# A two-expert-layer and attention kernel: shared items after all picks, routing spread over attention's slots

### Which function is being tuned?

```python
x = x + recurrence(layernorm(x))          # gated linear recurrence
x = x + moe(layernorm(x))                 # expert layer, first time
x = x + attention(layernorm(x))           # 16 heads of 16, causal, q, k and v of length one
x = x + moe(layernorm(x))                 # the same weights, second time

def moe(x):                               # 2048 tokens, 16 experts, hidden size 176
    shared = silu(x @ sw1) @ sw2
    scores = sigmoid(x @ gate_w.T)        # 4 groups of 4 experts
    group_scores = sum of the 2 best of each group
    masked = scores, kept in the 2 best groups only
    tw, ti = top_k(masked, 2)             # the picks: two experts a token
    tw = tw / (tw.sum() + 1e-20)
    return shared + sum over the two picks of tw * (silu(x @ w1[e]) @ w2[e])
```

### Which lines change?

In both expert layers, the plan is gone: all fresh sequences are normalized and gated first, then all picks and slots are found, and then the steps run without a break from 0 on; the tables come at step 4 (first layer) or 3 (second) instead of 8 or 6, with the weights of the picks among them. TensorE has nothing to do between the last gates and the first step except the rank matmuls. The attention weights are loaded and split into two float32r parts within the first layer. The read-back of the first layer's expert rows and their sums move into attention: four tiles ahead of its slots, then two tiles in each of slots 0 to 5. The second layer's routing of sequences 0 to 2 is spread: layernorm from slots 60, 88 and 115, one tile a slot, picks from slot 126. Of twelve tiles' sends, six stay in attention's slots 132 to 137 and six go to the second layer.

```diff
+        wqkv = [sb(f"wqkv{i}", [P, KD, 3 * D], F32R) for i in range(2)]
+        q_in, q_hi, q_lo = (sem(n) for n in ("q_in", "q_hi", "q_lo"))
+        SENT = 6
...
-        def moments_rows(dve, b):
-            for t in range(b * TT, (b + 1) * TT):
+        def moments_rows(dve, tiles):
+            for t in tiles:
                 ins = dve.bn_stats(mstats[:, t, :], x_all[:, t, :])
             ins.then_inc(m_self, 1)
             dve.wait_ge(m_self, count_dve.next("self"))
-            for t in range(b * TT, (b + 1) * TT):
+            for t in tiles:
                 dve.bn_aggr(mmv[:, t, :], mstats[:, t, :]).then_inc(m_ln, 1)
...
-        def normal_rows(act, turn, b):
+        def normal_rows(act, turn, b, tiles):
             act.wait_ge(m_rstd, turn * B + b + 1)
-            for t in range(b * TT, (b + 1) * TT):
+            for t in tiles:
                 act.activation(xm[:, t, 0:D], x_all[:, t, :], ACT.Identity, bias=mnb[:, t:t + 1], scale=mrstd[:, t:t + 1]).then_inc(m_xn, 1)
...
+        def chain_of_picks(dve, turn, g):
+            first = count_dve.n["self"]
+            route_groups(dve, turn, g)
+            route_experts(dve, turn, g)
+            route_ranks(dve, turn, g)
+            picks[turn, g] = range(first + 1, count_dve.n["self"] + 1)
+
+        def gather_sp(sp, turn, t, gy):
+            if t >= NGAT:
+                sp.wait_ge(m_comb, TOPK * (turn * NT + t - NGAT + 1))
+            sp.dma_start(gy[t % NGAT], ydst[t * TOPK * P:(t + 1) * TOPK * P, :].rearrange("(p k) d -> p k d", k=TOPK)).then_inc(m_gat[t % NGAT], 16)
+
+        def combine_dve(dve, turn, t, gy):
+            dve.wait_ge(m_gat[t % NGAT], 16 * (turn * (NT // NGAT) + t // NGAT + 1))
+            for k in range(TOPK):
+                dve.scalar_tensor_tensor(out=x_all[:, t, :], in0=gy[t % NGAT][:, k, :], scalar=wtop[k][:, t:t + 1],
+                                         in1=x_all[:, t, :], op0=ALU.mult, op1=ALU.add).then_inc(m_comb, 1)
+                if k == 0:
+                    dve.wait_ge(m_comb, TOPK * (turn * NT + t) + 1)
...
             dve.tensor_tensor(exc, inc, tk, ALU.subtract).then_inc(m_route, 1)
+
+        def route_weights(dve, turn, g):
+            link = linked(dve)
+            mine, n = tiles_of(turn, g)
             link(dve.tensor_tensor(wsum[:, mine], top[0][:, mine], top[1][:, mine], ALU.add))
             link(dve.tensor_scalar(wsum[:, mine], wsum[:, mine], TOP_EPS, None, ALU.add))
             link(dve.reciprocal(wsum[:, mine], wsum[:, mine]))
...
-                gy = [sbm(f"gy{i}", [P, TOPK, D]) for i in range(NGAT)]
+                if last:
+                    gy = [sbm(f"gy{i}", [P, TOPK, D])[:, :, :] for i in range(NGAT)]
+                else:
+                    stage_q = sbm("stage_q", [P, KD, 3 * D])
...
-                def order(rows, gates, groups, experts, ranks, rank, step):
-                    if turn == 0:
-                        for b in (0, 1):
-                            rows(b)
-                            gates(b)
-                        plan = ((groups, 0), 0, (experts, 0), 1, (ranks, 0), 2, (rank, 0), 3, (rows, 2), (gates, 2), 4, (rows, 3),
-                                (gates, 3), 5, (groups, 1), 6, (experts, 1), 7, (ranks, 1), (rank, 1))
-                        first = 8
-                    else:
-                        plan = ((rows, 3), 0, 1, (gates, 3), 2, (groups, 1), 3, (experts, 1), 4, (ranks, 1), (rank, 1), 5)
-                        first = 6
-                    for what in plan:
-                        if isinstance(what, int):
-                            step(what)
-                        else:
-                            what[0](what[1])
-                    for s in range(first, NI + 3):
-                        step(s)
-
-                first_tables = 8 if turn == 0 else 6
-
-                def none(*_):
-                    return None
+                late = [tiles_of(turn, g)[0] for g in range(2)]
+                late = [range(late[0].start if turn == 0 else SENT, late[0].stop), range(late[1].start, late[1].stop)]
+                s_tab = 4 if turn == 0 else 3
...
+                        if turn == 0:
+                            for kk in range(KD):
+                                sp.dma_start(stage_q[:, kk, :], w_qkv[kk * P:(kk + 1) * P, :]).then_inc(q_in, 16)
...
-                        for t in range(NT):
-                            if t >= NGAT:
-                                sp.wait_ge(m_comb, TOPK * (turn * NT + t - NGAT + 1))
-                            sp.dma_start(gy[t % NGAT][:, :, :], ydst[t * TOPK * P:(t + 1) * TOPK * P, :].rearrange("(p k) d -> p k d", k=TOPK)).then_inc(m_gat[t % NGAT], 16)
                         if last:
+                            for t in range(NT):
+                                gather_sp(sp, turn, t, gy)
...
-                        for g in new_groups:
-                            mine = tiles_of(turn, g)[0]
-                            send_pool(pool, turn, g, range(mine.start, mine.stop))
+                        for g in range(2):
+                            send_pool(pool, turn, g, late[g])
+                        if turn == 0:
+                            pool.wait_ge(q_hi, 1)
+                            pool.tensor_tensor(wqkv[1][:, :, :], stage_q[:, :, :], wqkv[0][:, :, :].bitcast(F32), ALU.subtract).then_inc(q_lo, 1)
...
-                        def step(s):
+                        for b in fresh:
+                            normal_rows(act, turn, b, tiles_in(b))
+                            gates_act(act, turn, b, bG)
+                        if turn == 0:
+                            act.wait_ge(q_in, 16 * KD)
+                            act.activation(wqkv[0][:, :, :], stage_q[:, :, :], ACT.Copy).then_inc(q_hi, 1)
+                        for s in range(NI + 3):
...
-                            dve.tensor_copy(tail[:, :], total[:, :]).then_inc(m_last, 1)
+                            for g in new_groups:
+                                route_weights(dve, turn, g)
...
-                        def step(s):
+                        for b in fresh:
+                            moments_rows(dve, tiles_in(b))
+                        for g in new_groups:
+                            chain_of_picks(dve, turn, g)
+                            slots_dve(dve, turn, g, bR)
+                        dve.tensor_copy(tail[:, :], base[1][:, :]).then_inc(m_last, 1)
+                        for s in range(NI + 3):
                             p = s - NSH
-                            if s == first_tables:
+                            if s == s_tab:
                                 tables()
...
-                        order(lambda b: moments_rows(dve, b), none, lambda g: route_groups(dve, turn, g),
-                              lambda g: route_experts(dve, turn, g), lambda g: route_ranks(dve, turn, g),
-                              lambda g: slots_dve(dve, turn, g, bR), step)
-
-                        dve.wait_ge(m_add, NSH * (turn + 1))
-                        for t in range(NT):
-                            dve.wait_ge(m_gat[t % NGAT], 16 * (turn * (NT // NGAT) + t // NGAT + 1))
-                            for k in range(TOPK):
-                                dve.scalar_tensor_tensor(out=x_all[:, t, :], in0=gy[t % NGAT][:, k, :], scalar=wtop[k][:, t:t + 1],
-                                                         in1=x_all[:, t, :], op0=ALU.mult, op1=ALU.add).then_inc(m_comb, 1)
-                                if k == 0:
-                                    dve.wait_ge(m_comb, TOPK * (turn * NT + t) + 1)
+                        if last:
+                            dve.wait_ge(m_add, NSH * (turn + 1))
+                            for t in range(NT):
+                                combine_dve(dve, turn, t, gy)
...
-                        def step(s):
+                        for b in fresh:
+                            gates_pe(pe, turn, b, bG)
+                        for g in new_groups:
+                            rank_pe(pe, turn, g, bR)
+                        for s in range(NI + 3):
...
-                stage_q = pball[:, :, :].rearrange("p i c -> p (i c)")[:, 0:KD * 3 * D].rearrange("p (k c) -> p k c", k=KD)
+                gy = [pball[:, i, :].rearrange("p (k d) -> p k d", k=TOPK) for i in range(NGAT)]
...
-                F_LN = [112, 114, 117]
-                F_NORM = [g + 1 for g in F_LN]
-                F_X = [[g + 2, g + 3] for g in F_LN]
-                F_GATE = [g + 4 for g in F_LN]
-                F_GROUP, F_EXPERT, F_RANKS, F_RANK = 122, 123, 124, 126
-                F_SEND = [127 + t for t in range(3 * TT)]
+                F_LN = [60, 88, 115]
+                F_NORM = [g + TT for g in F_LN]
+                F_X = [[g + TT + 2, g + TT + 3] for g in F_LN]
+                F_GATE = [g + TT + 4 for g in F_LN]
+                F_GROUP, F_EXPERT, F_RANKS, F_RANK, F_WEIGHTS = 126, 127, 128, 129, 131
+                F_SEND = [132 + t for t in range(SENT)]
 
```

(45 more changed lines are left out.)

### Where does the old version spend its time?

One profiled execution on the slowest core, in us unless ns is written; L12 is line 12 of the kernel. 1 busy time (PEld: TensorE's weight loads), 2 busy tenths in 40 slices (PEclk: granted clock), 3 DMA queues, 4 the chain that ended last, 5 costly groups with the idle time before them and its releaser, 6 DMA issues. The chain is left out here.

```text
span 962.4 us, 13305 instructions
## 1 busy us (share of the span) xinstructions
PE 679.6 (71%) x4036; PEld 509.5 (53%) x4036; DVE 511.6 (53%) x1316; ACT 346.2 (36%) x687; POOL 303.1 (31%) x571
## 2 busy tenths in 40 slices
PE   0944836464099991357889988989896828699980
PEld 0733625353099991335545545545463317699970
DVE  4765581518254444547577677667626115654435
ACT  1751833110034430222455555555543410134430
POOL 2203000043514552434234243144210640234550
PEclk9966975657599996656799999999957667799995
DMA  6001006011544426244442443343000244344327
GB/s 232 1 0 44 1 17 112 0 45 65 172 131 140 133 72 213 80 130 141 157 145 97 140 163 122 114 144 110 3 1 1 84 103 82 104 122 143 111 77 272
DMA packets 76335, 96.78 MB, mean 101 GB/s; under 512 B 6668, under 2 KB 66284, under 8 KB 76012
## 3 DMA queue, kind: packets, MB, share of 16 engines
q1 hardware_dynamic: 33228, 38.97, 14.6%
q10 hardware_dynamic: 35360, 35.93, 11.4%
q0 software_dynamic: 7680, 21.05, 6.2%
HBM read 34.61 MB, written 61.18 MB: 100 GB/s over the span
## 5 line engine op out<-in xcount | busy, mean ns | idle before, releaser
L1455 DVE TENSOR_REDUCE nmx<-bank 128x1 f32<-128x512 f32 (+3 forms) x176 | 104.7, 637 | 68.4 <-PE bank L1147 58.9
L785 POOL DMA_INDIRECT ydst<-yo_m,idb_m x96 | 92.1, 959 | 133.0 <-ACT yo_m L811 117.2
L965 PE MATMUL bank<-w2m_m,uT_m 88*128 (+1 forms) x512 | 126.3, 392 | 0.0
L1278 ACT ACTIVATE pball<-bank 128x384 f32<-128x384 f32 (+1 forms) x192 | 90.5, 523 | 95.4 <-PE bank L1171 95.4
L873 DVE SCALAR_TENSOR_TENSOR uu_m<-th_m,bank 128x352 f32<-128x352 f32 x64 | 33.3, 521 | 139.1 <-ACT th_m L805 138.8
L965 PEld LDWEIGHTS bank<-w2m_m,uT_m 88*128 88x128 f32 x512 | 96.5, 199 | 11.7
L666 POOL DMA_INDIRECT xreg<-xnm,slot x64 | 63.1, 986 | 75.5 <-DVE slot L659 57.3
L935 PE MATMUL bank<-w1m,xgt_m 128*128 x384 | 65.2, 313 | 0.0
L1141 PE MATMUL bank<-kT,qT 64*128 64x128 f32 (+3 forms) x256 | 53.5, 447 | 14.2 <-DVE nmx L1455 14.0
L1168 PE MATMUL bank<-qT,kT 64*128 64x128 f32 (+3 forms) x256 | 58.0, 449 | 3.6 <-ACT pball L1278 3.6
L935 PEld LDWEIGHTS bank<-w1m,xgt_m 128*128 128x128 f32 x384 | 57.6, 190 | 0.1
(11 more groups left out here) (243 smaller groups left out, 1408.6 us busy)
## 6 DMA issues: line engine op xcount, KB each, us to landing
xreg<-zrow ACTq DMA_DIRECT2D x34, 1032.0 KB, 5.4
xg_m<-xreg SPq DMA_DIRECT2D x96, 129.0 KB, 2.1
gy_m<-ydst SPq DMA_DIRECT2D x32, 256.0 KB, 4.3
w2m_m<-w SPq DMA_DIRECT2D x2, 2816.0 KB
w1m<-w SPq DMA_DIRECT2D x2, 1496.0 KB, 10.6
xreg<-zrow SPq DMA_DIRECT2D x16, 129.0 KB, 2.9
x_all<-x SPq DMA_DIRECT2D x4, 512.0 KB, 6.2
out<-x_all SPq DMA_DIRECT2D x4, 512.0 KB, 4.3
```

The costliest lines, as they stand in the source:

```text
L785: pool.indirect_dma_start(out=ydst, out_offset=bass.IndirectOffsetOnAxis(ap=idb[p % NID][:, i:i + 1].bitcast(U32), axis=0), in_=yo[p % NY] ...
L965: ins = pe.matmul(eY[i % 2][:, k * D:(k + 1) * D], uT[i % 2][:, k, m, :], w2f[:, cols], start=(m == 0), stop=(m == 1))
L1278: act.activation(pb[v % 2 * HG + 2 * pair_ + k][:, 0:w], SB[n % 3][:, 0:w], ACT.Exp).then_inc(c_p, 1)
L1455: dve.tensor_reduce(nmx[u % 2][:, h % 2, h // 2:h // 2 + nh, qt], XB[k % 2][:, 0:nh * (qt + 1) * P].rearrange("p (h w) -> p h w", h=nh), A ...
```

### How long did it take before?

| what | value |
|---|---|
| time, median of 3 runs | 963.58 us (963.29 to 964.4) |
| the profiled execution: time, span | 964.14 us, 962.4 us |
| busy: TensorE, VectorE, ScalarE, GpSimd | 679.6, 511.6, 346.2, 303.1 us |
| mean granted TensorE clock, share of full speed | 0.809 |
| row sends on GpSimd, 64 | 63.1 us, 0.986 us each |
| one group of weighted sums on VectorE, late in the second layer | 0.89 us for two instructions |
| L935, four matmuls of an expert step (first product), late in the second layer | 1.20 us |
| L965, eight matmuls of an expert step (second product): at 829 to 835 us, later | 3.41 us, 1.73 us |
| tables on VectorE, second layer, first read of the tiles to the next item's copy | 820.04 to 829.34 us |
| PEclk in windows of 10 us, 480 to 700 us (attention) | 1.00, in five of 22 0.83 to 0.87 |

### What happened to the run time?

The edit saved 3.6% of the run time.

| | before | after |
|---|---|---|
| time, median of 4 runs each | 963.43 us (960.73 to 964.4) | 926.62 us (923.85 to 935.06) |
| ratio, 95% interval | | 0.9637 (0.9572 to 0.9702) |
| the profiled execution: time, span | 964.14, 962.4 us | 923.85, 922.1 us |
| mean granted TensorE clock | 0.809 | 0.819 |
| busy TensorE, VectorE, ScalarE, GpSimd | 679.6, 511.6, 346.2, 303.1 us | 669.0, 514.8, 345.4, 303.2 us |

The kernel became about 37 us faster, and the engines do almost the same work: what went is waiting. The starts of the same pieces in the two profiled executions say where; the execution after is the fastest of its four, so that the stretches add up to 40 us and not to 37. A unit is one half of the heads of one sequence, so attention has eight, and a unit starts with its first q, k, v product.

The account below looks back on a forecast made before the run. Chains of dependences on VectorE, GpSimd and TensorE at half clock, not one engine, were taken to bind the kernel. The terms summed as 963.6 - 20 - 13 - 10 + 13 = 933.6 us, rounded to 934 us, range 919 to 951 us.

Parts of the forecast that it names:

- First layer: First expert layer: gates, picks and sends end earlier, so the experts begin near 243 us instead of 263 us, 20 us gained.
- the experts begin near 243 us: First expert layer: shared block starts near 200 us, tables stall it 5 to 10 us, experts follow 20 us earlier than before.
- Into attention: Attention's start: twelve of sixteen sums move into slots, splitting of attention weights moves ahead; about 13 us gained, less slots' cost.
- End of attention: Attention's end, held by GpSimd's sends: half of them leave and two sequences' gates move to earlier slots; 10 us gained.
- the gates of two sequences move to earlier slots at full clock: Attention's end: gate work moved earlier runs at full clock; with half the sends leaving, 10 us gained.
- Second layer: Second expert layer: shared items now follow the picks, so the experts start 8 to 17 us later; 13 us lost.
- The way to a slower kernel: Attention's middle at half clock for some 60 us adds 30 us, shared blocks lose 11 us: about 975 us; slower 0.05.

### Why was the prediction right, and where its sum was not?

The time was forecast as 934 us (919 to 951) and is 926.6 us: the direction and the range were right. The main cause of the outcome is the order of the first expert layer. With that order alone put back to the interleaved plan the kernel took 956.0 us instead of 926.6, so 29.4 of the 37 us are its work (26 us by the ratios to the kernel before, 0.9911 and 0.9637); the other changes together are worth 8 to 9 us. That the sum came out so close is in part luck: its terms were wrong by 14 and 8 us one way and by 10 and 3 us the other.

- **First layer, 20 us forecast, 34 us measured at the last expert product.** The mechanism was right in the main: the shared items had stood between the gates, at half clock, and with them out of the way gates, picks and sends come earlier. But TensorE was only half of it. In the kernel before, VectorE worked mostly on the picks of the first two sequences (164 to 178 us) before it came to the third sequence's layernorm, and TensorE stood 6.7 us each for the third and the fourth sequence's normalized rows; of the 31.5 us by which the last gates moved, 21 us arise before the third sequence's gates. Which of the two queues counts for how much was not tested apart. The gates were put at 184 us (182) and the end of the sends at 219 us (226): a send was priced at its 0.99 us of engine time, but they follow one another every 1.26 us, and the second sixteen, whose slots were known by 197.5 us, began when the first sixteen were through, at 205.7 us. The step that was mis-sized is "the experts begin near 243 us": they began at 231.3 us. The shared block was priced between full and half clock with up to 10 us for the tables; it ran from 195 us, at full clock from about 199 us to the tables, stopped for 9.6 us for them, went on at half clock, and met the experts' rows with 0.35 us to wait. That TensorE rests before the block has no part in this: with ten useless products in the gap, which raised the clock to 1.00, the experts began at 232.6 us and the time was 928.5 us.
- **Into attention, "about 13 us gained, less what the slots pay": 6.3 us gained and 2.8 us paid in unit 0.** (Attention's eight units are the halves of the heads of each sequence.) The sums were priced rightly: VectorE's serial sums went from 15.4 to 3.9 us. Moving the splitting of the weights gave nothing: from attention's first layernorm to its first product it is 9.7 us before and after. What the step left out is the barrier at the layer's end. It had stood behind the sums, where it cost VectorE 0.65 us; now it stands between the last expert store and the first read-back, 8.2 us from issue to issue where it was 2.5 us. The Trainium skill, "DMA: Bandwidth & Descriptors", section "Anatomy of one DMA — SWDGE (gpsimd) path", gives about 2.0 us of fixed cost for such a store, most of it completion; the 2.5 us of the kernel before, from the store's start, agree in size. The 5.7 us on top come with the barrier's new place; what in it takes so long no run shows.
- **End of attention, 10 us forecast, 6.7 us net.** The failed step is "the gates of two sequences move to earlier slots at full clock". The gates themselves ran mostly at full clock, but the granted clock fell to 0.50 around the moved work: attention's units 4 to 6 became 17.9 us longer, the end 24.6 us shorter. With the routing back in its old slots and only the sends halved, the units were as short as before the change, the end was 8.8 us shorter than before, and the kernel took 921.2 us: the spreading gained nothing, and by the medians it cost 5.5 us.
- **Second layer, 13 us loss forecast, 5.4 us measured.** The direction was right: the shared items no longer hide behind the picks. The term was sized too high because the estimate took the whole block as an addition; the items had not been free in the old order either, where VectorE's chain of picks and tables held most of the wait from 802 to 829 us.
- **The way to a slower kernel** was that attention's middle loses its full clock because gates and sums break TensorE's work. That is what the trace shows, 18 us of it instead of 30, and the end of attention gave nearly as much back (15.8 us of its 24.6 hang on the spreading).

Left open: how the two kinds of drop of the clock share the loss. One follows VectorE's 1.3 us wait for GpSimd's sum (at 520 and at 605 us), the other the gate products (at 544 us). Unit 6, with a drop of the first kind alone, became 6.8 us longer; unit 4, with one of the first kind and the beginning of the other, 9.9 us. With the layernorms three slots later the wait was gone and both units were about 5 us shorter in the profiled execution, but the median moved only from 926.6 to 924.5 us.

### What carries over to other kernels?

Filler work is not free when it stands in an in-order queue in front of the chain that sets the next stage's start: first finish that chain, then run the filler while something else, here the row sends, has to be waited for. Look at the queue of every engine for this: here shared items stood before gates on TensorE, and picks before layernorms on VectorE. The changed kernel still has such a place: the rank products of the first two sequences stand in TensorE's queue behind the last gates, VectorE waits 9.4 us for them (until 182.65 us), and the first send starts only at 185.2 us; no run shows what moving them would gain, and the shared block, which follows the second picks, ends no earlier than the sends. Before work is moved into a stage that looks full, ask what it does to the clock of the work around it: the layernorm and gates of two sequences, moved there, made units 4 and 6 of attention 9.9 and 6.8 us longer here. When work is moved across a barrier, price the barrier and the transfer behind it along with the work.

### What did the runs show of the hardware that was not expected?

- The clock fell after a short stop: TensorE stood 1.7 us (to 518.80 us), and the granted clock was 0.50 from 520 to 530 us, although the engine was busy in nearly all of that time (2.78 to 3.00 of 3 us). The same came again after a stop of 1.7 us to 605.24 us, with 0.50 from 605 to 615 us.
- Sixteen products of 16 columns each, which themselves ran mostly at 1.00, were followed by 13 us at 0.50; the same products of the next sequence, at 628 to 630 us, were not. In two other kernels with such gates they were: 0.50 from 633 to 639 us with ten useless products added to the first layer, and from 630.5 to 633 us with the layernorms three slots later. The kernels with such gates in attention's middle varied most from run to run, 923.85 to 935.06 us for the change and 914.43 to 926.27 us with the layernorms three slots later, against 920.14 to 922.73 us with the routing back in its old slots (four or five runs each).
